# Last FFN: first layer by columns, with each tile's expert weights streamed in

## The chip, the cores and the metric

One core of one Trainium2 chip runs the whole program. The metric is the device time of one execution in microseconds (us); the median of the runs shown stands for the kernel.

## The reference

Two attention layers and two mixture-of-experts FFNs on 16 x 256 = 4096 tokens of width 128. The change is in the last FFN, which computes, with 8 experts, 256 hidden values and the 2 best experts of each token:

```python
logits = flat @ Wr.T
weights, ids = jax.lax.top_k(logits, K)
weights = jax.nn.softmax(weights, axis=-1)
h = jnp.einsum('nc,efc->nef', flat, W1)
val, gate = (h[..., :F], h[..., F:])
act = val * jax.nn.silu(gate)
expert_outputs = jnp.einsum('nef,ecf->nec', act, W2)
out = jnp.einsum('nec,ne->nc', expert_outputs, router_weights)
```

## The kernel before

The program has five stages: linear attention, the first FFN with 64 experts, the second attention, the last FFN, and the sum of each token's two expert rows. Every engine has its own instruction list, and semaphores order them.

In the last FFN the tokens are first scattered by GpSimd into `rows1_in`, one region per expert, each row carrying its place for the way back. The work is cut into ND1 = 71 tiles of 128 rows, so that a tile belongs to one expert. VectorE lists the tiles: `tli[0:1, 0, t]` is the expert of tile t and `tli[0:1, 1, t]` its first row. The list is written in two parts (the semaphore `s_tiles` at 1 and 2), since the first EARLY = 40 tiles are known before the last group of tokens is routed. The weights of all 8 experts lie on the chip: `w1d` (2 MB, loaded once by SyncE, SP, at line 506 in the second attention) and `w2d` (1 MB, line 508).

For a tile t the engines do this:
- SP (`tile_in`, lines 522 to 524) reads the first row from `tli` into a register with `value_load` and issues the load of 128 rows into one of NQ1 = 4 slots of `xd`. `tile_after` (line 526) waits first until the tile four back has been turned (`s_xsTp`) and its places read (`s_dest`). Two loops over laps of four tiles, at lines 539 and 545, issue tiles 4 to 67; the first four tiles stand ahead of them and the last three behind.
- TensorE (PE) `d_in` (L1965) turns the tile into bank 0, and ScalarE (ACT) `d_in` (L916) copies it to `xdT`.
- PE `d_hidden` (L1969) multiplies with `xdT` as the stationary weights and the expert's 512 columns of `w1d` as the moving side; the result in bank 1 or 2 has tokens on partitions.
- ACT `d_silu` (L920) takes the gate half, VectorE (DVE) `d_act` (L1500) multiplies it with the value half into `ac`.
- PE `d_turn` (L1975) turns the two halves of `ac`, DVE `d_turn` (L1504) copies them to `acT`.
- PE `d_out` (L1983) multiplies `acT` with the expert's `w2d`, ACT `d_out` (L926) copies the result to one of four slots `yd`, and GpSimd (POOL) `tile_out` (L686) scatters it to `rows1_out` by `dest`, which DVE `d_dest` (L1508) has made. On the way POOL also scatters the rows of the last group of tokens (L666).

PE's order is written out by hand: at step t it issues the turn of tile t, the hidden layer of tile t + 2, the input turn of tile t + 4, and the output of tile t - 1. PE reads the expert's number into a register ahead of each hidden layer. The queues of ACT and DVE follow the same lags; `among` puts left-over work of the second attention and the router between the first tiles.

After the last tile SP waits for all scatters and loads the rows back (`choice`, L558); ACT and DVE sum them and SP stores the output.

The functions and the lines of SP's part that the diff touches:

```python
            def tile_in(t, q):
                row = sp.value_load(tli[0:1, 1, bass.ds(t, 1)], min_val=0, max_val=E1 * REG - P)
                sp.dma_start(xd[:, q, :], rows1_in[bass.ds(row, P), :]).then_inc(s_xs[q], 16)
...
            with sp.Fori(1, EARLY // NQ1) as lap:
                for q in range(NQ1):
                    tile_after(lap * NQ1 + q, q)
```

Of the kernel before, what the change touches and what calls it, by code (L numbers as in the profile page):

```python
# [25 lines left out]
ALU = mybir.AluOpType  # L26
# [12 lines left out]
GT = 4  # L39
# [35 lines left out]
ROUTED = 11  # L75
AHEAD = 2
NOW = 3
FILLS = 16 * 3
# [77 lines left out]
def build(nc, x, first_w, first_b, w1, b1t, w2, b2, second_w, W1t, W2t, out, const, masks, rope):  # L156
    with ExitStack() as ctx:
        def sb(name, shape, dt=F32):
            return ctx.enter_context(nc.sbuf_tensor("sb_" + name, shape, dt))

        def sem(name):
            return ctx.enter_context(nc.semaphore(name))
# [153 lines left out]

        w1d = sb("w1d", [P, E1, 2 * F1])
        w2d = sb("w2d", [P, E1, 2, P])
# [14 lines left out]
        dest = sb("dest", [P, ND1], U32)  # L333
        xdT = sb("xdT", [P, 2, P])
        sg = sb("sg", [P, 2, F1])
        ac = sb("ac", [P, 2, F1])
        acT = sb("acT", [P, 2, F1])
        yd = sb("yd", [P, NQ1, P])
# [52 lines left out]

        s_sg, s_ac, s_acTp = s_q, s_k, s_g
        s_acT, s_ydp, s_yd = (sem(n) for n in "s_acT s_ydp s_yd".split())
        s_choice, choice_from = s_w, 32 * NROUND
# [7 lines left out]
        scaled = [R[:].rearrange("p a j d -> p (a j) d")[:, i * GT:(i + 1) * GT] for i in range(2 * K0)]  # L402
        scaled += [PT[:, i].rearrange("p n c -> p (n c)")[:, 0:GT * P].rearrange("p (t d) -> p t d", d=P) for i in range(2)]

        block = ctx.enter_context(nc.Block())
# [21 lines left out]
        def stands_alone(eng):  # L427


            eng.sem_inc(s_step, 1)  # L430
# [7 lines left out]
        def _(sp):  # L438
# [55 lines left out]
            def fill(grp, i, h):  # L494
                g, p, r = grp.g, grp.par, i % RD
                if i == 0 and h == 0:
                    sp.wait_ge(s_parts, 96 * (g + 1))
                    sp.wait_ge(s_rl, g + 1)
                if after(g, 1) or i >= RD:
                    sp.wait_ge(s_st, 4 * (g * ND + i - RD) + 2 + 2 * h)  # L500
                if i < RD and not (at_first(g) and i < BY_HAND):
                    sp.dma_start(S[0:KR, :, 2 * r + h, :].bitcast(F32), RR[:].bitcast(F32)).then_inc(s_fill[h][r], 16)
                sp.dma_start(S[KR:KM, :, 2 * r + h, :].bitcast(F32), parts[p, :, :, 2 * i + h, :].rearrange("s d n -> d s n")
                             ).then_inc(s_fill[h][r], 16)
                if h == 0 and isinstance(g, int) and g == 1 and i == 4:
# [30 lines left out]
            sp.wait_ge(s_tiles, 1)  # L536
            for q in range(NQ1):
                tile_in(q, q)
            with sp.Fori(1, EARLY // NQ1) as lap:
                for q in range(NQ1):  # L540
                    tile_after(lap * NQ1 + q, q)
            for p in range(2):
                sp.wait_ge(s_scat1[p], 16 * GT * K1 * (NG // 2))
            sp.wait_ge(s_tiles, 2)
            with sp.Fori(EARLY // NQ1, ND1 // NQ1) as lap:
                for q in range(NQ1):
                    tile_after(lap * NQ1 + q, q)
            for q in range(ND1 % NQ1):
                tile_after(ND1 // NQ1 * NQ1 + q, q)

# [151 lines left out]
        def _(act):  # L702
# [210 lines left out]

            def d_in(t, p):
                act.wait_ge(s_xsTp, NPAIR + t + 1)
                act.activation(xdT[:, p], bank[0][:, 0:P], ACT.Copy).then_inc(s_xsT, 1)  # L916

            def d_silu(t, p):
                act.wait_ge(s_h, NPAIR + t + 1)
                act.activation(sg[:, p], bank[1 + p][:, F1:2 * F1], ACT.Silu).then_inc(s_sg, 1)  # L920
# [9 lines left out]
            raw_out(last, ND - 1)  # L930
            d_in(0, 0)
            d_in(1, 1)
            d_silu(0, 0)
            d_in(2, 0)
            d_silu(1, 1)
            d_in(3, 1)
            for t in range(ND1 + 1):
                if t + AHEAD < ND1:
                    d_silu(t + AHEAD, t % 2)
                if t + AHEAD + 2 < ND1:  # L940
                    d_in(t + AHEAD + 2, t % 2)
                if t in among:
                    among[t](last)
                if t:
                    d_out(t - 1, (t - 1) % 2)

# [11 lines left out]
        def _(dve):  # L958
# [538 lines left out]

            def d_act(t, p):
                dve.wait_ge(s_sg, ended + t + 1)
                dve.tensor_tensor(ac[:, p], bank[1 + p][:, 0:F1], sg[:, p], ALU.mult).then_inc(s_ac, 1)  # L1500
# [12 lines left out]
            divide(last, ND // 2 - 1)  # L1513
            for t in range(AHEAD + 1):
                d_dest(t)
            d_act(0, 0)
            d_act(1, 1)
            for t in range(ND1):
                d_turn(t, t % 2)
                if t + AHEAD + 1 < ND1:  # L1520
                    d_dest(t + AHEAD + 1)
                if t + AHEAD < ND1:
                    d_act(t + AHEAD, t % 2)
                if t in among:
                    among[t](last)
# [21 lines left out]
        def _(pe):  # L1547
# [410 lines left out]

            pe.wait_ge(s_w2c, 96)
            pe.wait_ge(s_tiles, 1)  # L1960
# [17 lines left out]
            def d_out(t, p, e):  # L1978
                pe.wait_ge(s_acT, t + 1)
                if t >= 2:  # L1980
                    pe.wait_ge(s_yd, t - 1)
                for c in range(2):
                    last = pe.matmul(bank[6 + p][:, 0:P], acT[:, p, c * P:(c + 1) * P],  # L1983
                                     w2d[:, bass.ds(e, 1), c, :].rearrange("p o n -> p (o n)"), start=(c == 0), stop=(c == 1))
                last.then_inc(s_ydp, 1)
# [7 lines left out]
            d_in(1)  # L1993
            experts = deque([expert(0)])
            d_hidden(0, 0, experts[-1])
            turn_values(last, ND // 2 - 1)
            d_in(2)
            experts.append(expert(1))
            d_hidden(1, 1, experts[-1])
            d_in(3)  # L2000
            for t in range(ND1 + 1):
                if t < ND1:
                    d_turn(t, t % 2)
                if t + AHEAD < ND1:
                    if t + AHEAD == EARLY:
                        pe.wait_ge(s_tiles, 2)
                    experts.append(expert(t + AHEAD))
                    d_hidden(t + AHEAD, t % 2, experts[-1])
                if t + AHEAD + 2 < ND1:
                    d_in(t + AHEAD + 2)  # L2010
                if t:
                    d_out(t - 1, (t - 1) % 2, experts.popleft())
                if t in among:
                    among[t](last)
# [62 lines left out]
```

## Time and profile before

| | us |
|---|---|
| median of 3 runs | 918.56 (916.23 to 919.37) |
| profiled execution | 924.1 |
| its span, first to last instruction | 922.1 |
| mean granted PE clock over the span | 0.907 |
| PE busy | 754.0 (82%) |
| DVE busy | 604.9 (66%) |
| ACT busy | 409.9 (44%) |
| POOL busy | 365.0 (40%) |

Starts are counted from the beginning of the span. Busy time is that of instructions that compute; register loads, branches, semaphore waits and the issuing of DMAs are not in it, so a queue such as SP's shows only as the starts and lengths of the DMAs that it issues. A float32 matmul is recorded as two passes, each with its own load of the stationary weights; a turn (transpose) is one pass. Records of consecutive matmuls overlap, since they are pipelined: the distance from one start to the next tells what each costs.

### The profile page before, as it was taken

What the parts mean: (1) busy time and instruction counts of PE and PEld (TensorE: products, weight loads), DVE (VectorE), ACT (ScalarE), POOL (GpSimd) and SP (SyncE); (2) the same over time, 40 slices, a digit from 0 to 9 for tenths busy, and PEclk for the clock granted to TensorE, in tenths of its full rate; (3) what the DMA queues carried; (4) which work ended last, traced back from release to release, by engine and by line L of the source; (5) the groups of instructions that cost most, each with busy time, mean ns of one, the idle gap of its engine ahead of it and who ended that gap; (6) DMA issues with size and microseconds to landing.
All of it is one profiled execution on the core that took longest, in us unless ns stands there. A gap on an engine that the chain in (4) does not pass through costs nothing.

```text
span 922.1 us, 19936 instructions
## 1 busy us (share of the span) xinstructions
PE 754.0 (82%) x6280; PEld 521.6 (57%) x6280; DVE 604.9 (66%) x2071; ACT 409.9 (44%) x987; POOL 365.0 (40%) x483
## 2 busy tenths in 40 slices
PE   6888888853999951588999999999999898999980
PEld 2565666532444430366766666776777675666650
DVE  4568777773555542566677778787777774855546
ACT  3356545532111122245555555554555454445544
POOL 2254443333333215770053544445030304676660
PEclk9899788975899985669999999999999999999995
DMA  9999200000799921835765675757464501233218
GB/s 205 292 387 405 80 13 12 13 12 23 212 342 341 342 65 35 213 110 155 259 169 167 156 181 145 188 140 175 131 174 132 154 23 50 81 94 85 74 54 273
DMA packets 117344, 142.08 MB, mean 154 GB/s; under 512 B 11106, under 2 KB 75624, under 8 KB 116998
## 3 DMA queue, kind: packets, MB, share of 16 engines
q1 hardware_dynamic: 107686, 123.53, 46.5%
q0 software_dynamic: 8416, 16.86, 6.4%
q8 instruction: 51, 0.84, 0.4%
q10 hardware_dynamic: 1152, 0.52, 0.2%
q14 instruction: 39, 0.32, 0.1%
HBM read 72.36 MB, written 44.83 MB: 127 GB/s over the span
## 4 chain that ended last, share of the span: by engine, by line
PE 57%; DVE 19%; DMA 8%; ACT 7%; issue 6%; POOL 1%; SPq 1%; DVEq 0%; ACTq 0%; POOLq 0%
PE banks L1830 6%; PE banks L1969 6%; DMA sb_S<-sb_mT 4%; PE bank L1744 4%; PE bank L1983 3%; PE bank L1871 3%; DVE sb_mx L1302 3%; PE bank L1856 3%; PE bank L1612 3%; PE banks L1832 3%; DVE sb_hT L1168 2%; PE bank L1858 2%; ACT sb_gT L806 2%; PE bank L1857 2%; PE bank L1975 1%
## 5 line engine op out<-in xcount | busy, mean ns | idle before, releaser
L1302 DVE TENSOR_REDUCE sb_mx<-banks 128x3 f32<-128x384 f32 x256 | 139.5, 556 | 80.1 <-PE banks L1832 76.2
L877 ACT ACTIVATE sb_PT<-bank 128x384 f32<-128x384 f32 x256 | 122.5, 489 | 132.6 <-PE bank L1858 128.8
L1830 PE MATMUL banks<-sb_S 120*128 120x256 f32 x512 | 129.0, 336 | 11.8 <-DMA sb_S<-parts 7.0
L1856 PE MATMUL bank<-sb_S 122*128 122x256 f32 x256 | 104.2, 407 | 13.5 <-DMA sb_S<-sb_mT 12.4
L649 POOL DMA_INDIRECT sb_R<-slots_out,sb_gidx x96 | 96.8, 1008 | 34.0 <-issue 26.8
L666 POOL DMA_INDIRECT rows_in<-sb_xg,sb_srow x64 | 63.0, 985 | 90.8 <-DVEq L1395 73.4
L1830 PEld LDWEIGHTS banks<-sb_S 120*128 120x128 f32 x512 | 82.6, 203 | 26.9 <-issue 14.5
L686 POOL DMA_INDIRECT rows_out<-sb_yd,sb_dest x71 | 69.0, 972 | 37.6 <-DVE sb_dest L1508 25.1
L1969 PE MATMUL banks<-sb_w1d,sb_xdT 128*128 x142 | 74.8, 609 | 1.8 <-issue 1.0
L1832 PE MATMUL banks<-sb_maskq,sb_identb 128*128 128x256 bf16 x256 | 75.3, 294 | 0.0
L1858 PE MATMUL bank<-sb_maskk,sb_identb 128*128 128x256 bf16 x256 | 73.7, 288 | 0.0
L1857 PE MATMUL bank<-sb_S 122*128 122x256 f32 x256 | 72.7, 284 | 0.0
L1856 PEld LDWEIGHTS bank<-sb_S 122*128 122x128 f32 x256 | 50.7, 198 | 27.3 <-ACT sb_PT L877 13.7
L806 ACT ACTIVATE sb_gT<-sb_hT 128x512 f32<-128x512 f32 x32 | 20.1, 630 | 95.7 <-DVE sb_hT L1168 95.7
L1500 DVE TENSOR_TENSOR sb_ac<-banks,sb_sg 128x256 f32<-128x256 f32 x71 | 30.1, 424 | 44.2 <-ACT sb_sg L920 44.2
L627 POOL DMA_INDIRECT sb_xs<-xf_rows,sb_sid x32 | 32.1, 1005 | 62.5 <-PE bank L1719 30.0
L920 ACT ACTIVATE sb_sg<-banks 128x256 f32<-128x256 f32 x71 | 27.2, 383 | 61.4 <-PE banks L1969 61.4
L1857 PEld LDWEIGHTS bank<-sb_S 122*128 122x128 f32 x256 | 50.1, 196 | 7.0 <-issue 7.0
L584 POOL TENSOR_TENSOR sb_rs<-sb_ve,sb_mhalf 128x4 f32<-128x4 f32 (+1 forms) x32 | 33.3, 1042 | 43.0 <-DVE sb_ve L993 42.9
L572 POOL TENSOR_TENSOR sb_rs<-sb_ve,sb_mhalf 128x4 f32<-128x4 f32 x8 | 8.3, 1038 | 104.4 <-DVE sb_ve L993 104.4
L1612 PE MATMUL bank<-sb_Q,sb_K 128*64 128x64 f32 x768 | 38.9, 255 | 12.3 <-DVE sb_K L1056 10.9
L1983 PEld LDWEIGHTS bank<-sb_w2d,sb_acT 128*128 128x128 f32 x284 | 37.5, 192 | 20.0 <-issue 19.6
(323 smaller groups left out, 1724.2 us busy)
## 6 DMA issues: line engine op xcount, KB each, us to landing
sb_S<-sb_RR SPq DMA_DIRECT2D x60, 384.0 KB
rows_in<-sb_zrow SPq DMA_DIRECT2D x8, 2080.0 KB, 24.1
sb_w1r<-w SPq DMA_DIRECT2D x32, 512.0 KB, 6.1
sb_w2r<-w SPq DMA_DIRECT2D x32, 512.0 KB, 7.5
sb_S<-parts SPq DMA_DIRECT2D x128, 96.0 KB
parts<-sb_qkh SPq DMA_DIRECT2D x32, 256.0 KB
sb_xd<-rows_in SPq DMA_DIRECT2D x71, 65.0 KB, 1.9
parts<-sb_qkl SPq DMA_DIRECT2D x16, 256.0 KB
```

Of the source, the lines that this page charges most:

```text
L649: pool.indirect_dma_start(out=R[:, grp.par, t * K0 + k, :], out_offset=None, in_=slots_out[:, :], in_offset=bass.IndirectOffsetOnAxis(ap=g ...
L686: pool.indirect_dma_start(out=rows1_out[:, :], out_offset=bass.IndirectOffsetOnAxis(ap=dest[:, t:t + 1], axis=0), in_=yd[:, t % NQ1, :], i ...
L877: act.activation(PT[:, i % 2, n, :], bank[4 + n % 2][:, P:512], ACT.Exp, scale=SCORE_SCALE).then_inc(s_exp, 1)
L1302: dve.tensor_reduce(m[:, n // GB, n % GB], bank[n % GB][:].rearrange("p (c n) -> p c n", c=4)[:, 1:4, :], AX.X, ALU.max).then_inc(s_maxr, 1)
L1612: last = pe.matmul(bank[6 - lv % 2 if lv else 1][h * HB:(h + 1) * HB, t * HB:(t + 1) * HB], K[:, p, mine], Q[:, p, mine], start=True, stop ...
L1830: pe.matmul(bank[b][:, c * 2 * P:(c + 1) * 2 * P], SQ[0:KM, 2 * r + h, n0:n0 + P], keys, start=(c == 0), stop=False, skip_group_check=True)
L1832: pe.matmul(bank[b][:, P:3 * P], identb[:], maskq[:].rearrange("p a b -> p (a b)"), start=False, stop=True, skip_group_check=True).then_in ...
L1856: pe.matmul(bk[:, 0:2 * P], k1, q, start=True, stop=False, skip_group_check=True)
L1857: pe.matmul(bk[:, 2 * P:4 * P], k0, q, start=False, stop=False, skip_group_check=True)
L1858: last = pe.matmul(bk[:, P:3 * P], identb[:], maskk[:].rearrange("p a b -> p (a b)"), start=False, stop=True, skip_group_check=True)
L1969: pe.matmul(bank[1 + p][:], xdT[:, p], w1d[:, bass.ds(e, 1), :].rearrange("p o n -> p (o n)"), start=True, stop=True).then_inc(s_h, 1)
L1983: last = pe.matmul(bank[6 + p][:, 0:P], acT[:, p, c * P:(c + 1) * P], w2d[:, bass.ds(e, 1), c, :].rearrange("p o n -> p (o n)"), start=(c ...
```

## The change

The hidden layer is computed transposed. The expert's four blocks of 128 columns of the first layer are now PE's stationary weights, and the turned tile `xdT` is the moving side (128 columns). The result comes out with hidden units on partitions, as the second layer needs it, so that the turn of `ac` on PE, its copy on DVE and `acT` are dropped. `w1d` shrinks from all eight experts to four slots, and SP loads the 256 KB of a tile's expert for each of the 71 tiles, with a second `value_load`. The one load of 2 MB is dropped. SP's loops are written out, without the added semaphore steps between waits. Hidden results get three banks, `xdT`, `sg` and `ac` three slots, and the lead of the hidden layer grows from two tiles to three, that of the input turn from four to five.

```diff
-        w1d = sb("w1d", [P, E1, 2 * F1])
+        w1d = sb("w1d", [P, NQ1, 2 * F1])
...
-                if h == 0 and isinstance(g, int) and g == 1 and i == 4:
-                    sp.dma_start(w1d[:], W1t.rearrange("p (e n) -> p e n", e=E1)).then_inc(s_w2c, 16)
...
-            def tile_after(t, q):
-                sp.wait_ge(s_xsTp, NPAIR + t - NQ1 + 1)
-                stands_alone(sp)
-                sp.wait_ge(s_dest, t - NQ1 + 1)
-                stands_alone(sp)
-                tile_in(t, q)
+            def weights_in(t):
+                e = sp.value_load(tli[0:1, 0, bass.ds(t, 1)], min_val=0, max_val=E1 - 1)
+                sp.dma_start(w1d[:, t % NQ1], W1t.rearrange("p (e n) -> p e n", e=E1)[:, bass.ds(e, 1), :].rearrange("p o n -> p (o n)")
+                             ).then_inc(s_w1d[t % NQ1], 16)
...
+            for t in range(NQ1):
+                tile_in(t, t)
+                weights_in(t)
+            for t in range(NQ1, ND1 + 2):
+                if t == EARLY:
...
+                if t < ND1:
+                    sp.wait_ge(s_xsTp, NPAIR + t - NQ1 + 1)
+                    sp.wait_ge(s_dest, t - NQ1 + 1)
+                    tile_in(t, t % NQ1)
+                if t - 2 >= NQ1:
+                    sp.wait_ge(s_h, NPAIR + t - 2 - NQ1 + 1)
+                    weights_in(t - 2)
...
-            def d_turn(t, p):
-                dve.wait_ge(s_acTp, ended + t + 1)
-                dve.tensor_copy(acT[:, p], bank[4 + p][:, 0:F1]).then_inc(s_acT, 1)
...
-            def d_hidden(t, p, e):
+            def d_hidden(t):
+                pe.wait_ge(s_w1d[t % NQ1], w1d_from[t % NQ1] + 16 * (t // NQ1 + 1))
                 pe.wait_ge(s_xsT, NPAIR + t + 1)
-                pe.matmul(bank[1 + p][:], xdT[:, p], w1d[:, bass.ds(e, 1), :].rearrange("p o n -> p (o n)"), start=True, stop=True
-                          ).then_inc(s_h, 1)
+                for c in range(2 * F1 // P):
+                    last = pe.matmul(hidden_bank[t % DEEP][:, c * P:(c + 1) * P], w1d[:, t % NQ1, c * P:(c + 1) * P], xdT[:, t % DEEP],
+                                     start=True, stop=True)
+                last.then_inc(s_h, 1)
...
-            def d_turn(t, p):
+            def d_out(t, p):
+                e = expert(t)
                 pe.wait_ge(s_ac, ended + t + 1)
-                for c in range(2):
-                    last = pe.transpose(bank[4 + p][:, c * P:(c + 1) * P], ac[:, p, c * P:(c + 1) * P], ident)
-                last.then_inc(s_acTp, 1)
...
+            for t in range(ND1):
+                if t == EARLY:
+                    pe.wait_ge(s_tiles, 2)
+                d_out(t, t % 2)
+                if t + DEEP < ND1:
+                    d_hidden(t + DEEP)
+                if t + DEEP + 2 < ND1:
+                    d_in(t + DEEP + 2)
```

## Rows read from the trace of the kernel before

**Rows 1.** Windows of the middle of the last FFN: length, busy (count) by engine, clock, DMA.

```profile
840.00:880.00 40.00, 40.00 (x218) 26.70 (x217) 21.90 (x72) 19.92 (x72) 23.29 (x24) 1.00 0.29 77
```

**Rows 2.** Timeline of PE over one tile: start, us, line, x count.

```profile
852.05 0.61 PE L1983 MATMUL bank<-sb_w2d,sb_acT 128*128 x4
852.49 0.38 PE L1975 MATMUL bank<-sb_cst,sb_ac 128*128 128x128 f32 x2
852.71 1.02 PE L1969 MATMUL banks<-sb_w1d,sb_xdT 128*128 x2
853.57 0.27 PE L1965 MATMUL banks<-sb_cst,sb_xd 128*128 128x128 f32 x1
853.68 0.28 PE L1983 MATMUL bank<-sb_w2d,sb_acT 128*128 x1
```

**Rows 3.** Waits in the last FFN: us in total, times, longest.

```profile
ACT sb_sg L920 <- PE banks L1969: 61.4, 70, 1.9
```

**Rows 4.** Timeline of SP's queue: the first four tile loads, before any wait.

```profile
758.63 0.37 SPq L524 DMA_DIRECT2D sb_xd<-rows_in  x1
759.80 0.37 SPq L524 DMA_DIRECT2D sb_xd<-rows_in  x1
760.93 0.34 SPq L524 DMA_DIRECT2D sb_xd<-rows_in  x1
762.03 0.34 SPq L524 DMA_DIRECT2D sb_xd<-rows_in  x1
```

**Rows 5.** Timeline of SP's queue: two loads in the loop of line 545.

```profile
842.98 0.35 SPq L524 DMA_DIRECT2D sb_xd<-rows_in  x1
844.50 0.34 SPq L524 DMA_DIRECT2D sb_xd<-rows_in  x1
```

**Rows 6.** Longest wait of SP's queue, 760 to 896 us: total, times, longest.

```profile
SPq L430 <- DVE sb_dest L1508: 15.3, 21, 5.4
```

**Rows 7.** Eight passes of 128 columns with eight weight loads, and PE's next start.

```profile
776.96 1.06 PE L1905 MATMUL banks<-sb_wc,sb_attT 128*128 128x128 f32 x8
777.86 0.38 PE L1975 MATMUL bank<-sb_cst,sb_ac 128*128 128x128 f32 x2
```

**Rows 8.** Waits, 440 to 480 us: the only one of PE on a transfer.

```profile
PE bank L1856 <- DMA sb_S<-sb_mT: 1.5, 2, 1.0
```

**Rows 9.** Timeline of DVE: the first places.

```profile
771.48 0.47 DVE L1508 SCALAR_TENSOR_TENSOR sb_dest<-sb_xd,sb_tl 128x1 uint32<-128x1 f32 x3
```

**Rows 10.** DMA issues: x count, KB each, median us from issue to landing.

```profile
sb_w1r<-w SPq DMA_DIRECT2D x32, 512.0 KB, 6.1
...
sb_X<-x SPq DMA_DIRECT2D x1, 256.0 KB, 2.8
```

**Rows 11.** Timeline: the last tiles, up to the load of the results.

```profile
892.04 1.02 PE L1969 MATMUL banks<-sb_w1d,sb_xdT 128*128 x2
...
893.11 0.38 ACT L920 ACTIVATE sb_sg<-banks 128x256 f32<-128x256 f32 x1 [0.80 <-PE banks L1969]
...
893.52 0.42 DVE L1500 TENSOR_TENSOR sb_ac<-banks,sb_sg 128x256 f32<-128x256 f32 x1 [0.77 <-ACT sb_sg L920]
...
893.57 0.61 PE L1983 MATMUL bank<-sb_w2d,sb_acT 128*128 x4
...
894.22 0.28 ACT L926 ACTIVATE sb_yd<-bank 128x128 f32<-128x128 f32 x1 [0.39 <-PE bank L1983]
...
897.21 0.97 POOL L686 DMA_INDIRECT rows_out<-sb_yd,sb_dest  x1 [0.30 <-issue]
...
898.49 0.97 POOL L686 DMA_INDIRECT rows_out<-sb_yd,sb_dest  x1 [0.30 <-issue]
...
900.73 7.11 SPq L558 DMA_DIRECT2D sb_S<-rows_out  x8
```

**Rows 12.** Windows of the first attention: length, busy of PE first, clock after POOL.

```profile
80.00:86.00 6.00, 4.05 (x70) 2.94 (x68) 5.79 (x18) 2.16 (x5) 2.35 (x5) 1.00 1.03 403
...
206.00:212.00 6.00, 2.21 (x30) 1.62 (x30) 2.87 (x4) 2.25 (x5) 3.36 (x7) 0.50 0.14 44
```

More of the change, by code:

```diff
@@ L18 @@
-from collections import deque
 from contextlib import ExitStack
@@ L76 @@
 AHEAD = 2
+DEEP = 3
 NOW = 3
@@ L333, in build @@
         dest = sb("dest", [P, ND1], U32)
[L334 to L337, printed above, removed]
+        xdT = sb("xdT", [P, DEEP, P])
+        sg = sb("sg", [P, DEEP, F1])
+        ac = sb("ac", [P, DEEP, F1])
         yd = sb("yd", [P, NQ1, P])
@@ L390, in build @@
         s_xmore, s_place, s_dest = (sem(n) for n in ("s_xmore", "s_place", "s_dest"))
-        s_sg, s_ac, s_acTp = s_q, s_k, s_g
-        s_acT, s_ydp, s_yd = (sem(n) for n in "s_acT s_ydp s_yd".split())
+        s_sg, s_ac = s_q, s_k
+        s_w1d0, s_ydp, s_yd = (sem(n) for n in "s_w1d0 s_ydp s_yd".split())
+        s_w1d, w1d_from = [s_w1d0, s_g, s_beta, s_xb], [0, NG, NG, NG]
         s_choice, choice_from = s_w, 32 * NROUND
@@ L403, in build @@
         scaled += [PT[:, i].rearrange("p n c -> p (n c)")[:, 0:GT * P].rearrange("p (t d) -> p t d", d=P) for i in range(2)]
+        hidden_bank = [bank[1], bank[2], bank[4]]
         block = ctx.enter_context(nc.Block())
@@ L536, in _ @@
             sp.wait_ge(s_tiles, 1)
[L537 to L549, printed above, removed]
+            for t in range(NQ1):
[3 more added lines that the diff above has]
+                if t == EARLY:
+                    for p in range(2):
+                        sp.wait_ge(s_scat1[p], 16 * GT * K1 * (NG // 2))
+                    sp.wait_ge(s_tiles, 2)
+                if t < ND1:
[5 more added lines that the diff above has]
+                    weights_in(t - 2)
             out_t = out.rearrange("(t p) d -> p t d", p=P)
@@ L912, in _, with d_in, d_silu @@
             last = Group(NG // 2 - 1, 1, 0)
-            def d_in(t, p):
+            def d_in(t):
                 act.wait_ge(s_xsTp, NPAIR + t + 1)
-                act.activation(xdT[:, p], bank[0][:, 0:P], ACT.Copy).then_inc(s_xsT, 1)
-            def d_silu(t, p):
+                act.activation(xdT[:, t % DEEP], bank[0][:, 0:P], ACT.Copy).then_inc(s_xsT, 1)
+            def d_silu(t):
                 act.wait_ge(s_h, NPAIR + t + 1)
-                act.activation(sg[:, p], bank[1 + p][:, F1:2 * F1], ACT.Silu).then_inc(s_sg, 1)
+                act.activation(sg[:, t % DEEP], hidden_bank[t % DEEP][:, F1:2 * F1], ACT.Silu).then_inc(s_sg, 1)
             def d_out(t, p):
@@ L930, in _ @@
             raw_out(last, ND - 1)
[L931 to L941, printed above, removed]
+            d_in(0)
+            d_in(1)
+            for t in range(DEEP):
+                d_silu(t)
+                d_in(t + 2)
+            for t in range(ND1):
+                if t + DEEP < ND1:
+                    d_silu(t + DEEP)
+                if t + DEEP + 2 < ND1:
+                    d_in(t + DEEP + 2)
                 if t in among:
                     among[t](last)
-                if t:
-                    d_out(t - 1, (t - 1) % 2)
+                d_out(t, t % 2)
             act.wait_ge(s_gsub, 2)
@@ L1496, in late_names, with d_act @@
                 dve.sem_inc(s_gsub, 1)
-            def d_act(t, p):
+            def d_act(t):
                 dve.wait_ge(s_sg, ended + t + 1)
-                dve.tensor_tensor(ac[:, p], bank[1 + p][:, 0:F1], sg[:, p], ALU.mult).then_inc(s_ac, 1)
-            def d_turn(t, p):
-                dve.wait_ge(s_acTp, ended + t + 1)
-                dve.tensor_copy(acT[:, p], bank[4 + p][:, 0:F1]).then_inc(s_acT, 1)
+                dve.tensor_tensor(ac[:, t % DEEP], hidden_bank[t % DEEP][:, 0:F1], sg[:, t % DEEP], ALU.mult).then_inc(s_ac, 1)
             def d_dest(t):
@@ L1513, in _ @@
             divide(last, ND // 2 - 1)
-            for t in range(AHEAD + 1):
+            for t in range(NQ1):
                 d_dest(t)
-            d_act(0, 0)
-            d_act(1, 1)
+            d_act(0)
+            d_act(1)
+            d_dest(NQ1)
+            d_act(2)
             for t in range(ND1):
[L1519 to L1523, printed above, removed]
+                if t + DEEP + 2 < ND1:
+                    d_dest(t + DEEP + 2)
+                if t + DEEP < ND1:
+                    d_act(t + DEEP)
                 if t in among:
@@ L1957, in _ @@
             last = Group(NG // 2 - 1, 1, 0)
-            pe.wait_ge(s_w2c, 96)
+            pe.wait_ge(s_w2c, 80)
             pe.wait_ge(s_tiles, 1)
@@ L1982, in d_out @@
                 for c in range(2):
-                    last = pe.matmul(bank[6 + p][:, 0:P], acT[:, p, c * P:(c + 1) * P],
+                    last = pe.matmul(bank[6 + p][:, 0:P], ac[:, t % DEEP, c * P:(c + 1) * P],
                                      w2d[:, bass.ds(e, 1), c, :].rearrange("p o n -> p (o n)"), start=(c == 0), stop=(c == 1))
@@ L1993, in _ @@
             d_in(1)
-            experts = deque([expert(0)])
-            d_hidden(0, 0, experts[-1])
+            d_hidden(0)
             turn_values(last, ND // 2 - 1)
             d_in(2)
-            experts.append(expert(1))
-            d_hidden(1, 1, experts[-1])
+            d_hidden(1)
             d_in(3)
[L2001 to L2012, printed above, removed]
+            d_hidden(2)
+            d_in(4)
+            for t in range(ND1):
+                if t == EARLY:
+                    pe.wait_ge(s_tiles, 2)
+                d_out(t, t % 2)
+                if t + DEEP < ND1:
+                    d_hidden(t + DEEP)
+                if t + DEEP + 2 < ND1:
+                    d_in(t + DEEP + 2)
                 if t in among:
```

2 lines of the change are left out of this document (removed).

## The prediction

> **What bounds the kernel now.** I read the windows of the last FFN first. In the forty microseconds from 840 on PE is busy for all of them at a granted clock of 1.00, ACT and DVE for half [rows 1]. PE is the bound of this stage, and the view of waits agrees: what ACT's gates wait for, 70 times in 71, is PE's hidden layer [rows 3]. The timeline of PE over one tile then gives the price of each part by the distances between starts [rows 2]: output 0.44 (four passes of 0.11), turn of `ac` 0.22, hidden layer 0.86, input turn 0.11, in all 1.63 us from 852.05 to 853.68. So much speaks for the change, whose visible part shortens PE's list.
>
> The second reading is of a queue that no busy share shows: SP's, which loads the tiles. Its first four loads stand behind one another with no wait between them in the code. Their starts lie 1.17, 1.13 and 1.10 apart, and only 0.34 to 0.37 of that is the issue itself [rows 4]. The rest, about 0.77, goes into reading the row number into a register, checking it and making the address; SP does these one after the other, and the next read begins when the issue is over. In the loop it is 1.52 from one load to the next [rows 5], in a stretch for which the view of SP's waits lists none. Its longest wait in the whole stage, on the places, sums to 15.3 us of 136 [rows 6]. So SP at one load a tile is already busy for most of PE's 1.63.
>
> **The change part by part.**
>
> *PE, turn removed.* 0.22 a tile less. DVE's copy `acT` goes too, but DVE is at half load and off the path.
>
> *PE, hidden layer by columns.* Four float32 matmuls of 128 columns are eight passes, each with its own weight load. The nearest row has just this form: eight passes with eight loads took 0.90 until PE's next start [rows 7]; at the 0.11 of the output's passes it is 0.88 [rows 2]. I take 0.88, against 0.86 before; the loads hide beside the passes. PE's tile becomes 0.44 + 0.88 + 0.11 = 1.43 us, 0.20 less than before. The register read of the expert's number is only moved on PE, where today it lies under the passes that are queued ahead of it, since PE has no idle time with it [rows 1]; if PE idles, it lies under that.
>
> *SP, a second load per tile.* This is the term that decides. Every tile now has two register reads and two issues on the one queue. A weight load has the same steps as a tile load (read, check, address, issue), and I price it by the three distances of rows 4, 1.13 on average: 2.27 for both. Three semaphore waits a tile remain. The loop of before, with two waits, steps around them and loop arithmetic, costs 1.52 - 1.13 = 0.39 more than the straight code [rows 4, 5], most of which goes with the loop. The waits' own cost is between 0 and 0.39; I take 0.05, because the straight form is the nearer row. SP's tile: 2.32 us, bounds 2.20 (two of the shortest distance, free waits) to 2.66.
>
> 2.32 is above PE's 1.43, and SP's list has no slack to hide it in. SP comes to be behind everyone: the hidden layer and the input turn four tiles back, which it waits for, were fed two to four of its own laps earlier, so its waits are always satisfied. From some tile on, every hidden layer waits for its weights. Queued behind that wait on PE are the next input turn and the next output; ACT, DVE and POOL then wait for PE at SP's pace, and all of them have room (POOL at 1.28 from scatter to scatter [rows 11]).
>
> *Where it starts.* SP starts at the same moment, but now issues eight loads rather than four before its first wait: 758.6 + 8 x 1.13 = 767.7, ahead of the first places, which DVE has at 771.7 [rows 9]. Then come tile 4 (issue at about 772.5), tile 5 (773.6), tile 6 (774.7), the weights of tile 4 (775.9), and from there one pair each 2.32. The weights of tile 68 are issued 64 pairs later, 775.9 + 148.5 = 924.4; tiles 69 and 70 need only weights, 1.13 each, so the last issue is at 926.6.
>
> *Landing.* The trace has no 256 KB load beside these tiles. The one of `X` at the start took 2.8 us, a 512 KB load in a crowded queue 6.1 [rows 10]. I take 2.8, since 256 KB per 2.32 us crowds nothing (110 GB/s, where 403 were moved [rows 12]); bounds 1.9 (the tile's own 65 KB, by the median in the same view) to 6.1, and this counts once, at the end. The last hidden layer starts at 929.4, against 892.04 [rows 11]: 37.4 later.
>
> *The tail.* Before, 8.69 us lie between the last hidden layer's start and the loading of the results (892.04 to 900.73 [rows 11]), with POOL some scatters behind. After: eight passes 1.06 [rows 7], gate 0.05 + 0.38, product 0.03 + 0.42, output 0.1 + 0.65 until the copy starts, copy 0.28, scatter 0.1 later, 2.24 from its start to SP's load: 5.3 us, since POOL now has no backlog. That gives back 3.4. SP loads the results at 934.7, 34.0 later than before; the final sum behind it is untouched.
>
> *The 2 MB load dropped* at line 506. PE's only wait for a transfer around it, 1.5 us in forty, belongs to another tile, the shifted maxima [rows 8]. I take 0; bounds -1.5 and 0, for what that transfer might have been held up by it.
>
> *Slots, banks and leads.* Three banks and three slots with a lead of three tiles are at least what the two with a lead of two were; 0, hidden under SP's pace.
>
> **Sum.** +34.0 on a profiled execution of 924.1 us (span 922.1), so 958.1 there. The profiled execution lies 5.5 above the median of the runs, 918.56; on the median I get 952.6, say 953.
>
> **A rule beside the row.** The Trainium skill, page "DMA: Bandwidth & Descriptors", section "Latency and other measured facts", puts the floor of a register load from memory at about 0.6 us and says that the compiler unrolls it by four to spread that cost. It speaks against this change, which puts two on one queue per tile. With the rows' issue of 0.34 it would make 0.94 a load, 1.88 a tile, and as an estimate 918.6 + 34.0 - 64 x 0.44 = 924. The trace shows 0.77 beside the issue, with the address work in it [rows 4], and the sum goes by that.
>
> **The rivals.**
>
> *Faster: SP keeps up and PE sets the pace.* Then 66 tiles save 0.20 each, 13.5 us, and the median is 905. POOL's 1.28 would still be below PE's 1.43. For it: the stage is bound by PE today [rows 1]. Against it: SP would have to issue a load every 0.72, and the shortest distance in the trace is 1.10 [rows 4]. The point from which the change loses is where 64 pairs cost 34.0 less than in my sum, 2.32 - 0.53 = 1.79 a tile, 0.9 a load. Nothing in the rows is that short. Chance 0.05; no change, within 0.3% (about what a measurement of this kernel can tell from none), needs just that 1.79: 0.02. Slower by less than I say, by the short register load of the paragraph above, 924: 0.03.
>
> *Slower still: PE loses its clock.* PE would be idle for 0.9 of 2.32 us, busy for 62%. At 67% the first attention was granted 1.00, at 37% 0.50 [rows 12]. At the lower of the two levels, 1.2 GHz, PE's tile is 2 x 1.43 = 2.86, longer than SP's, and 64 tiles cost 0.54 more each: 987. Against it: 62% lies by the row with 1.00; and a PE that has fallen behind SP is busy throughout, as where it had 1.00 [rows 1], and catches up at 1.43 a tile. Chance 0.04.
>
> *The transfers set the pace.* Four slots allow a landing of 4 x 2.32 less the hidden layer, some 8 us, before they do; even 6.1 stays below. It would add 3 us at the end and is inside the range.
>
> **How the numbers follow.** SP sets the pace and the price is near the straight-line distances: 0.86. Its own range: 2.20 gives -7.7, landing 1.9 another -1; 2.50 gives +11.5, a landing of 6.1 another +3. I give 942 to 968, which leaves out the faster rival, the clock's and the worst waits (2.66, 975). Slower by over 0.3% has 0.93 (0.86 + 0.04 + 0.03), the same 0.02, faster 0.05.
>
> **What would show it right or wrong.** Right: SP's issues alternate between `xd` and `w1d` at 1.1 to 1.2 us and hardly wait; hidden layers are 2.3 us apart, and PE's idle time there is put down to the transfer into `w1d`; PE's busy share between 800 and 900 falls to six or seven tenths; eight passes of line 1969's successor take 0.88 to 0.90; the last FFN ends some 34 us later and everything before 765 and behind SP's load of the results is as it was. Wrong: a distance between two of SP's issues under 0.9; PE full throughout at 1.43 a tile; the granted clock at 0.5 over the stage with PE full; or POOL, ACT or DVE full while SP waits.

## The result and the profile after

The changed kernel takes 957.51 us (median of 10 runs, 953.96 to 965.83) where the kernel before, run beside it, took 919.76 (10 runs, 916.23 to 925.17). The ratio is 1.0403, 95% interval 1.0368 to 1.0437: slower, by 37.8 us, with 953 (942 to 968) predicted. The profiled execution has a span of 956.1 us against 922.1.

The windows of the last FFN come first, as they did before (length, busy time and count of PE, PEld, DVE, ACT, POOL, then granted clock, DMA share, GB/s):

```profile
840.00:880.00 40.00, 28.32 (x213) 24.86 (x212) 9.46 (x34) 12.10 (x51) 16.23 (x18) 1.00 0.57 167
880.00:920.00 40.00, 30.84 (x232) 27.32 (x233) 9.47 (x34) 12.38 (x52) 16.61 (x18) 1.00 0.56 166
```

PE was busy for all of the middle window [rows 1]; now it is for 71% of that window and 77% of the next, at the same clock of 1.00. ACT, DVE and POOL are at less than half. So no engine of the columns is full, and the bound has to be looked for where no busy share is shown. The waits of 760 to 935 us (in total, times, longest) say what PE lacks:

```profile
ACT sb_sg L920 <- PE banks L1966: 72.4, 47, 2.8
...
PEld banks L1966 <- DMA sb_w1d<-W1t: 31.9, 40, 2.0
PE banks L1966 <- DMA sb_w1d<-W1t: 24.0, 36, 1.8
...
PEld bank L1966 <- DMA sb_w1d<-W1t: 13.6, 17, 1.7
...
PE bank L1966 <- DMA sb_w1d<-W1t: 10.3, 15, 1.6
```

Gates still wait for hidden layers, as in [rows 3], but hidden layers now wait for their weights. A transfer can be late because it is slow or because it is issued late. The list of transfers (queue, count, KB each, median us from issue to landing) answers the first:

```profile
sb_w1d<-W1t SPq DMA_DIRECT2D x71, 256.0 KB, 3.0
...
sb_xd<-rows_in SPq DMA_DIRECT2D x71, 65.0 KB, 2.4
```

3.0 us to landing with four slots is not slow when a slot comes round every 4 x 2.3 us. The timeline of SP's queue (start, length, line) answers the second; the first lines are the opening of the stage, the last its middle:

```profile
756.45 0.37 SPq L528 DMA_DIRECT2D sb_w1d<-W1t  x1
757.58 0.34 SPq L524 DMA_DIRECT2D sb_xd<-rows_in  x1
758.69 0.34 SPq L528 DMA_DIRECT2D sb_w1d<-W1t  x1
759.79 0.34 SPq L524 DMA_DIRECT2D sb_xd<-rows_in  x1
...
848.98 0.34 SPq L524 DMA_DIRECT2D sb_xd<-rows_in  x1
850.09 0.34 SPq L528 DMA_DIRECT2D sb_w1d<-W1t  x1
851.27 0.34 SPq L524 DMA_DIRECT2D sb_xd<-rows_in  x1
852.38 0.34 SPq L528 DMA_DIRECT2D sb_w1d<-W1t  x1
853.55 0.34 SPq L524 DMA_DIRECT2D sb_xd<-rows_in  x1
```

The issues alternate. In mid-stage they are 1.11 and 1.17 apart, and a tile takes 2.28 us; in the opening, where nothing is waited for, they are 1.10 to 1.13 apart. That SP does not wait can be seen in its own list of waits, 755 to 935 us:

```profile
SPq L555 <- DMA rows_out<-sb_yd,sb_dest: 11.7, 1, 11.7
SPq L545 <- DVE sb_dest L1502: 2.6, 1, 2.6
SPq L527 <- PE banks L1966: 2.1, 8, 0.3
SPq L527 <- PE bank L1966: 1.1, 5, 0.3
SPq L523 <- PE banks L1960: 0.2, 1, 0.2
```

The first is the end of the stage, the second its start; what is left in between is 3.4 us, where the waits for the places alone had 15.3 before [rows 6]. PE follows at SP's pace; its timeline (start, length, line, and in brackets the idle time before and what ended it) over one tile:

```profile
850.79 1.16 PE L1966 MATMUL banks<-sb_xdT,sb_w1d 128*128 128x128 f32 x8 [0.81 <-DMA sb_w1d<-W1t]
851.78 0.27 PE L1960 MATMUL banks<-sb_cst,sb_xd 128*128 128x128 f32 x1
851.89 0.64 PE L1976 MATMUL bank<-sb_w2d,sb_ac 128*128 x4
853.08 1.16 PE L1966 MATMUL bank<-sb_xdT,sb_w1d 128*128 128x128 f32 x8 [0.55 <-DMA sb_w1d<-W1t]
```

Hidden layer, next turn, output, and then nothing until weights land: 2.29 us from one hidden layer to the next, where a tile took 1.63 [rows 2]. The turn of `ac` is gone, and PE spends what it saved, and more, waiting. The last tiles, on all engines:

```profile
920.27 2.56 SPq L528 DMA_DIRECT2D sb_w1d<-W1t  x3
...
926.17 1.06 PE L1966 MATMUL banks<-sb_xdT,sb_w1d 128*128 128x128 f32 x8
...
927.30 0.97 POOL L686 DMA_INDIRECT rows_out<-sb_yd,sb_dest  x1 [0.33 <-issue]
...
928.65 0.97 POOL L686 DMA_INDIRECT rows_out<-sb_yd,sb_dest  x1 [0.38 <-issue]
...
932.47 0.97 POOL L686 DMA_INDIRECT rows_out<-sb_yd,sb_dest  x1 [0.30 <-issue]
...
934.72 2.92 SPq L558 DMA_DIRECT2D sb_S<-rows_out  x5
```

SP loads the results at 934.72, where before it was 900.73 [rows 11]: 34.0 later, and this is the whole of the difference of the two spans, 956.1 - 922.1. The stage itself grew by more. From SP's first tile load to its load of the results it took 142.1 us before (758.63 to 900.73) and takes 179.4 now (755.28 to 934.72), 37.3 more, close to the 37.8 between the medians.

### The profile page after: what moved, and what is told of

Its sections match the earlier page's. It is cut to its first block, busy times and chain, and to the rows that moved or that the text cites. A ratio compares the mean times of both kernels' runs of the same rounds, so it can differ in the third digit from the quotient of the medians.

```text
span 956.1 us, 20580 instructions
## 1 busy us (share of the span) xinstructions
PE 753.6 (79%) x6564; PEld 551.1 (58%) x6564; DVE 580.1 (61%) x2000; ACT 402.5 (42%) x987; POOL 365.7 (38%) x483
## 4 chain that ended last, share of the span: by engine, by line
PE 46%; DVE 17%; DMA 12%; issue 8%; ACT 7%; SPq 6%; POOL 2%; ACTq 0%; DVEq 0%; POOLq 0%
PE banks L1825 6%; DMA sb_w1d<-W1t 5%; DMA sb_S<-sb_mT 4%; PE bank L1739 4%; PE bank L1851 3%; PE bank L1866 3%; DVE sb_mx L1300 3%; PE banks L1827 3%; PE bank L1607 2%; DVE sb_hT L1166 2%; PE bank L1853 2%; PE bank L1852 2%; ACT sb_gT L806 2%; SPq L527 2%; PE banks L1966 2%
## 5 line engine op out<-in xcount | busy, mean ns | idle before, releaser
L1966 PE MATMUL banks<-sb_xdT,sb_w1d 128*128 128x128 f32 x384 | 55.6, 288 | 24.3 <-DMA sb_w1d<-W1t 24.0
L1966 PEld LDWEIGHTS banks<-sb_xdT,sb_w1d 128*128 128x128 f32 x384 | 47.2, 194 | 31.9 <-DMA sb_w1d<-W1t 31.9
L1498 DVE TENSOR_TENSOR sb_ac<-banks,sb_sg 128x256 f32<-128x256 f32 x48 | 20.3, 424 | 73.8 <-ACT sb_sg L920 73.8
L920 ACT ACTIVATE sb_sg<-banks 128x256 f32<-128x256 f32 x48 | 18.4, 384 | 72.4 <-PE banks L1966 72.4
L1976 PE MATMUL bank<-sb_w2d,sb_ac 128*128 x284 | 46.0, 285 | 2.2 <-DVE sb_ac L1498 1.3
```

The lines of the kernel that those rows point to most:

```text
L1966: last = pe.matmul(hidden_bank[t % DEEP][:, c * P:(c + 1) * P], w1d[:, t % NQ1, c * P:(c + 1) * P], xdT[:, t % DEEP], start=True, stop=True)
```

## The experiments

The theory: SP's list sets the pace. Each tile costs it two register reads with their bounds check and two issues, one after the other, and neither the bytes nor the slots matter. The rivals: the transfers (bytes, landing, slots), PE's own register read of the expert, and the new order of waits. Every diff is against the changed kernel unless it says otherwise.

**One read less.** The weights' expert is `t % E1`, so the choice of the expert is left out.

```diff
 def weights_in(t):
-    e = sp.value_load(tli[0:1, 0, bass.ds(t, 1)], min_val=0, max_val=E1 - 1)
-    sp.dma_start(w1d[:, t % NQ1], W1t...[:, bass.ds(e, 1), :]...
+    sp.dma_start(w1d[:, t % NQ1], W1t...[:, t % E1, :]
```

> The changed kernel with the weight load's register read left out: tile t takes the first-layer weights of expert t mod 8, so the choice of the expert is left out in that layer; the transfers stay (71 of 256 KB). Theory (SP's own work sets the pace): a weight load then costs SP about 0.4 us in place of 1.15, a tile 1.6 in place of 2.34, and the time is 957.5 - 64 x 0.74 = 910 (906 to 916). Rival (the transfers into w1d set the pace, as PE's waits on them read): nothing changes, 957 (953 to 961), hidden layers still 2.3 us apart.

Measured: 923.37 us, ratio 1.0036 [1.0008, 1.0064]. SP's timeline:

```profile
851.40 0.34 SPq L524 DMA_DIRECT2D sb_xd<-rows_in  x1
851.78 1.22 SPq L527 DMA_DIRECT2D sb_w1d<-W1t  x1
853.81 0.34 SPq L524 DMA_DIRECT2D sb_xd<-rows_in  x1
854.20 0.43 SPq L527 DMA_DIRECT2D sb_w1d<-W1t  x1
855.45 0.34 SPq L524 DMA_DIRECT2D sb_xd<-rows_in  x1
```

With the same transfers and one read less, 34 of the 38 us are gone: the bytes did not cost them. The weights now go out 0.38 behind the tile, and a quiet tile takes 1.64, as expected. But the time missed its range by 7 us. Some issues are long (1.22 here, which makes that tile 2.41), SP waits now and then, and the mean over all tiles is 1.87. Besides, 1.64 is no faster than PE was before [rows 2], so 910 was too low for that pace in any case.

**A quarter of the bytes.** Three quarters of each tile's first-layer weights are left out from tile 4 on.

```diff
 def weights_in(t):
     e = ...
+    n = 2 * F1 if t < NQ1 else 2 * F1 // 4
-    sp.dma_start(w1d[:, t % NQ1], ...
+    sp.dma_start(w1d[:, t % NQ1, 0:n], ...
```

> The changed kernel, but from tile 4 on only the first 128 of the 512 columns of the first layer's weights are loaded (64 KB for 256 KB; three quarters of the weights are left out), with all register reads and issues kept. Theory (SP's own work sets the pace): the time stays, 957 (953 to 961), SP's issues 1.1 to 1.2 us apart. Rival (the transfers set the pace): a quarter of the bytes, PE is no longer held, about 905 to 920.

Measured: 956.98 us, 1.0391 [1.0336, 1.0447]. A quarter of the bytes gives nothing back; the rival that the transfers set the pace falls.

**One read more**, of a value that nothing uses.

```diff
 def weights_in(t):
+    sp.value_load(tli[0:1, 0, bass.ds(t, 1)], min_val=0, max_val=E1 - 1)
     e = ...
```

> The changed kernel with one more register read in each weight load, its value unused; the bytes and the issues stay. Theory (SP's own work sets the pace): read, check and bound add 0.5 to 0.6 us to each of 66 tiles, 957.5 + 36 = 994 (988 to 1000). Rival (the transfers set the pace): 957 (953 to 961).

Measured: 992.93 us, 1.0776 [1.0727, 1.0825]: 35.4 more than the change. SP's timeline:

```profile
851.86 0.33 SPq L524 DMA_DIRECT2D sb_xd<-rows_in  x1
853.54 0.33 SPq L529 DMA_DIRECT2D sb_w1d<-W1t  x1
854.70 0.33 SPq L524 DMA_DIRECT2D sb_xd<-rows_in  x1
```

The weights' load is now 1.68 behind the tile's, where it was 1.11. The tile shown takes 2.84, the median tile 2.81, which is 0.53 more than in the change. A read with its bounds check costs that much, and all of it shows in the time (35.4 us over 66 tiles are 0.54 each).

**One read for both loads.** The row number holds the expert in its upper bits, so the second read becomes a shift.

```diff
 def tile_in(t, q):
     row = ...
+    rows[t] = row
     ...
 def weights_in(t):
-    e = sp.value_load(tli[0:1, 0, bass.ds(t, 1)], min_val=0, max_val=E1 - 1)
+    e = (rows.pop(t) >> 12).with_bounds(min_val=0, max_val=E1 - 1)
```

> The changed kernel with one register read per tile: the expert is taken from the row number that SP already holds (row divided by the 4096 rows of a region). Same result, same transfers. Theory (SP's own work sets the pace): a tile costs SP about 1.15 + 0.6 = 1.75 us, the time is 957.5 - 64 x 0.59 = 920 (914 to 926), about the kernel before. Rival (the transfers set the pace): 957 (953 to 961).

Measured: 927.56 us, 1.0078 [1.0054, 1.0102]. SP's timeline:

```profile
852.26 0.33 SPq L527 DMA_DIRECT2D sb_xd<-rows_in  x1
852.82 0.33 SPq L531 DMA_DIRECT2D sb_w1d<-W1t  x1
853.97 0.33 SPq L527 DMA_DIRECT2D sb_xd<-rows_in  x1
```

The quiet tile is 1.71, against 1.75 expected, and again the time is above its range (by 1.6), through longer distances between. Thirty microseconds come back with the full work still done.

**Half of the weights from ACT.** ACT reads the expert and issues the load for odd tiles, four tiles ahead, behind a gate.

```diff
 (SP)
-    if t - 2 >= NQ1:
+    if t - 2 >= NQ1 and t % 2 == 0:
 (ACT) def d_silu(t):
     ...
+    n = t + NQ1
+    if n < ND1 and n % 2:
+        ...
+        e = act.value_load(tli[0:1, 0, bass.ds(n, 1)], min_val=0, max_val=E1 - 1)
+        act.dma_start(w1d[:, n % NQ1], W1t...[:, bass.ds(e, 1), :]...
```

> The changed kernel with the weights of every odd tile from tile 5 on read and issued by ACT, behind its gate four tiles earlier; the same bytes, the same number of register reads and issues in all. Theory (SP's own work sets the pace): SP has three loads per two tiles, 1.75 us a tile, ACT 0.93 + 0.57 = 1.5; with the stalls that the run with one read per tile showed on top, 927 (920 to 934). Rival (transfers, or the number of issues whoever makes them, set the pace): 957 (953 to 961).

Measured: 938.65 us, 1.0213 [1.0185, 1.0242], above the range. ACT's timeline shows why:

```profile
853.58 0.38 ACT L920 ACTIVATE sb_sg<-banks 128x256 f32<-128x256 f32 x1 [1.74 <-PE banks L1973]
854.27 0.34 ACTq L926 DMA_DIRECT2D sb_w1d<-W1t  x1
854.66 0.28 ACT L916 ACTIVATE sb_xdT<-banks 128x128 f32<-128x128 f32 x1 [0.70 <-issue]
```

The read and the issue stand between the gate and the copy of the next input. The copy comes 0.70 later for them, and the view of waits puts 23.6 us in 33 such gaps. Part of SP's list went to an engine with room, but ahead of work that PE waits for. That this delay makes up the whole of the miss was not tried by a run of its own.

**Eight slots, weights issued right behind the tile**, with reads and issues as in the change.

```diff
+NW = 8
-w1d = sb("w1d", [P, NQ1, 2 * F1])
+w1d = sb("w1d", [P, NW, 2 * F1])
...
-if t - 2 >= NQ1:
-    sp.wait_ge(s_h, NPAIR + t - 2 - NQ1 + 1)
-    weights_in(t - 2)
+if t >= NW:
+    sp.wait_ge(s_h, NPAIR + t - NW + 1)
+weights_in(t)
```

> The changed kernel with eight slots of first-layer weights in place of four, each tile's weights issued right behind its tile load, two tiles earlier; register reads, issues and bytes as in the change. Theory (SP's own work sets the pace): 957 (952 to 961), steady distance 2.28 us a tile. Rival (a landing that four slots are too few to cover sets the pace): 905 to 930.

Measured: 959.7 us, 1.0425 [1.0395, 1.0455]. Slots and lead are not the bound.

**Eight slots and one read**, the read without its bounds check (the run above and the one-read run together).

```diff
-row = sp.value_load(tli[0:1, 1, bass.ds(t, 1)], min_val=0, max_val=E1 * REG - P)
+row = sp.value_load(tli[0:1, 1, bass.ds(t, 1)]).with_bounds(min_val=0, max_val=E1 * REG - P)
```

> Eight slots, one register read per tile (the expert is the row number divided by the 4096 rows of a region) and no bounds check on it; same result. Theory (SP's own work set the pace): SP's tile falls to about 1.45 us, no more than PE's 1.45 to 1.55 as the run without the read showed it, and the eight slots cover the landing that four did not cover there; about 1.6 us a tile with stalls, 927.6 - 64 x 0.23 = 913 (905 to 919), below the kernel before (920.3 in the last comparison). Rival (the column form costs PE or the DMA queues more than the turn did, so that it cannot win): 920 to 930.

Measured: 917.08 us, 0.9984 [0.9963, 1.0005]: level with the kernel before. PE's timeline:

```profile
851.37 0.27 PE L1964 MATMUL banks<-sb_cst,sb_xd 128*128 128x128 f32 x1
851.75 0.71 PE L1980 MATMUL bank<-sb_w2d,sb_ac 128*128 x4
```

The output starts 0.38 behind the input turn, where 0.11 had done in the change; the wait is put down to "issue", and in between PE reads the expert's number. The view of waits has 15.3 us in 35 such gaps of the weight load (line 1980). Not all of them hold PE up: the kernel before has 19.6 us in 67 gaps of the same kind (its line 1983) with PE busy throughout. But the late start of the output does: what SP's pace had hidden is now on the path. The next run says how much of it.

**The same, with PE's read ahead**: PE reads the next tile's expert behind the hidden layer, ahead of the input turn's wait, also without the bounds check.

```diff
 (against the run above)
-def d_out(t, p):
-    e = expert(t)
+def d_out(t, p, e):
...
...
-    return pe.value_load(tli[0:1, 0, bass.ds(t, 1)], min_val=0, max_val=E1 - 1)
+    return pe.value_load(tli[0:1, 0, bass.ds(t, 1)]).with_bounds(min_val=0, max_val=E1 - 1)
...
-    d_out(t, t % 2)
+    d_out(t, t % 2, e)
     if t + DEEP < ND1:
         d_hidden(t + DEEP)
+    if t + 1 == EARLY:
+        pe.wait_ge(s_tiles, 2)
+    if t + 1 < ND1:
+        e = expert(t + 1)
```

> The kernel with eight slots and one unchecked register read per tile on SP, and PE's own read of the expert's number moved from just ahead of the output layer to behind the hidden layer, ahead of the wait of the next input turn, without its bounds check; same result. Theory: there PE's register read, no longer hidden once SP keeps up, cost 15.3 us of issue waits ahead of the output layer; without them PE's tile comes to 1.45 to 1.55 in place of 1.7, and the time is 917 - 8 = 909 (904 to 913). Rival (the scatters' landing or POOL hold the tiles at 1.7 anyway): 915 to 919.

Measured: **911.49 us, 0.9929 [0.9903, 0.9954]**: 0.7% faster than the kernel before, clear of the noise, though the gain is small. Windows and PE's timeline:

```profile
840.00:880.00 40.00, 39.29 (x340) 38.25 (x339) 15.13 (x52) 19.23 (x79) 25.21 (x27) 1.00 0.79 239
```

```profile
842.11 1.06 PE L1970 MATMUL banks<-sb_xdT,sb_w1d 128*128 128x128 f32 x8
843.01 0.27 PE L1964 MATMUL banks<-sb_cst,sb_xd 128*128 128x128 f32 x1
843.12 0.61 PE L1979 MATMUL bank<-sb_w2d,sb_ac 128*128 x4
843.56 1.06 PE L1970 MATMUL banks<-sb_xdT,sb_w1d 128*128 128x128 f32 x8
```

PE is full again, with 340 matmuls in the window where the change had 213. A tile is 0.90 + 0.11 + 0.44 = 1.45 us, which is the forecast's 1.43 for PE. The stage as a whole does not reach it: its 70 distances from tile load to tile load average 121.2 / 70 = 1.73. So about 6.5 us are gained, where the forecast's faster rival, PE at its own pace throughout, had 13.5.

**PE's read ahead alone**, without its bounds check, in the change as it was.

> The changed kernel with PE's register read moved behind the hidden layer and unchecked, as in the fastest variant, and nothing else. Theory: while SP sets the pace PE's read is hidden, 957 (953 to 961). Rival (PE's read is part of the loss in the changed kernel too): 945 to 952.

Measured: 958.24 us, 1.0421 [1.0378, 1.0465]. The edit that was worth 5.6 us between the last two runs (917.08 to 911.49; 5.0 by the ratios) is worth nothing while SP sets the pace.

**The kernel before with SP's loops written out**, to see whether the loop of line 545 cost it anything.

```diff
 (against the kernel before)
-with sp.Fori(1, EARLY // NQ1) as lap:
-    for q in range(NQ1):
-        tile_after(lap * NQ1 + q, q)
...
+for t in range(NQ1, ND1):
+    ...
+    tile_in(t, t % NQ1)
```

> The kernel before with SP's two loops of tile loads written out, without the added semaphore steps, and nothing else changed; same result. Theory: SP at one load a tile (1.2 us straight, 1.5 in the loop) is not the bound before, PE at 1.63 is; 919, no change within 0.4%. Rival (the loop's 1.95 us at every lap's end already holds tiles back): 911 to 916.

Measured: 918.78 us, 0.9999 [0.9979, 1.0018]. SP's wait for the places rose from 15.3 us [rows 6] to 40.4, so the straight code is cheaper, but SP only waits longer: it was not the bound before, and writing out its loop is no part of the loss.

**What makes the longer distances?** Two runs look for what the run with one read less had missed. The first gives it eight slots:

> The run without the weight load's register read (tile t takes expert t mod 8 in the first layer; the choice of the expert is left out there), with eight slots of weights in place of four, issued right behind the tile. Theory: of the 13 us by which that run missed its 910, PE's 14 us of waits on the transfers are taken by the slots, PE's exposed register read stays: about 917 (913 to 920). Rival (SP's stalls alone made the miss): 923 as with four slots.

Measured: 923.51 us, 1.004 [1.0018, 1.0061], as without: the slots are not it. The second gives it a quarter of the bytes:

> The choice of the expert (tile t takes expert t modulo E1) and, from tile 4 on, three quarters of each tile's first-layer weights are left out. Open from the run without the second read: its SP distances were 1.63 us in quiet stretches, but every few tiles one was 2.2 to 2.9, some with an issue of 0.9 to 1.5 us in place of 0.43, and that cost it some 0.15 us a tile. If the bytes in flight hold SP's issue up (four times as many queued as it takes now), a quarter of them should take the long issues away: none over 0.6 us between 800 and 880, and the time falls from 923 to 915 (911 to 918). Rival: the long distances have nothing to do with the bytes moved: they stay, at the same spacing of 11 to 14 us, and the time stays 922 (919 to 926).

Measured: 919.0 us, 0.9998 [0.9977, 1.002], between the two expectations, at the lower edge of the rival's range. SP's timeline:

```profile
836.40 0.34 SPq L524 DMA_DIRECT2D sb_xd<-rows_in  x1
836.79 1.02 SPq L528 DMA_DIRECT2D sb_w1d<-W1t  x1
```

The long issues are still there (1.02 here, 1.09 and 1.36 further on), with a quarter of the bytes in flight. So the bytes don't make them. The bytes may account for some 4 us of the time, but the two intervals overlap. What makes the long issues was not found, and stays open.

**All runs side by side.** If the whole difference arises in this stage, then the time from SP's first tile load to its last must move with the total. Both ends stand in each run's tile view of `xd` (758.6 and 885.5 before); the last column is the ratio less one, times 919 us.

| kernel | first to last tile load | against 126.9 | by the ratio |
|---|---|---|---|
| before | 126.9 | | |
| the change | 163.9 | +37.0 | +37.0 |
| one read more | 197.9 | +71.0 | +71.3 |
| a quarter of the bytes | 165.0 | +38.1 | +35.9 |
| eight slots | 165.6 | +38.7 | +39.1 |
| PE's read ahead alone | 163.8 | +36.9 | +38.7 |
| half from ACT | 142.7 | +15.8 | +19.6 |
| one read for both | 131.4 | +4.5 | +7.2 |
| one read less | 131.2 | +4.3 | +3.3 |
| one read less, eight slots | 133.1 | +6.2 | +3.7 |
| one read less, a quarter | 126.8 | -0.1 | -0.2 |
| before, loops written out | 124.8 | -2.1 | -0.1 |
| eight slots, one read | 125.6 | -1.3 | -1.5 |
| and PE's read ahead | 121.2 | -5.7 | -6.5 |

One column comes from one queue in one profiled execution, the other from the times of all runs; they agree within 4 us in every line. This places the loss in the stage. By itself it does not name SP, since through the four slots SP's loads follow whichever queue sets the pace, as they follow PE in the kernel before; SP is named by the runs with more and with fewer reads.

## Why the prediction was right, and where it was lucky

**The bound** was named rightly: SP's list, 86% of the chances. More and less of the suspected cost moved the time by +35 and -34 us, and bytes, slots and PE's read by nothing.

**SP's tile.** Predicted: twice 1.13 from the first four loads [rows 4] and 0.05 for the waits, 2.32. Measured: 2.28 in quiet stretches, and 2.21 in the change's own opening (757.58 to 759.79), without a wait. So the two loads were taken 0.06 too long, and the three satisfied waits, or what comes with them, cost 0.07. With the longer distances now and then, the mean of the 64 pairs is (920.27 - 770.31) / 64 = 2.34, tile 4's weights going out at 770.31. The term is right within 0.02, with small errors that offset each other.

**The start** was placed 5.6 us too late (tile 4's weights at 775.9). 3.3 of it is that the stage itself began at 755.3, not 758.6. That may not be put down to the dropped 2 MB load: the run with eight slots, which also drops it, began at 759.9, and the one with the loops written out, which keeps it, at 755.8. The other 2.3 is the wait for the first places, which ended sooner.

**The landing.** Predicted 2.8, measured 3.0. The last hidden layer starts 3.7 behind the last issue, at 926.17, since the last two weight loads come 1.1 apart and PE still has the tile before in hand.

**The tail was mis-sized**, and this is the one term of the sum whose reasoning failed: 5.3 us from the last hidden layer to the loading of the results, "since POOL now has no backlog". It was 934.72 - 926.17 = 8.55, as before (8.69). The estimate followed the last tile alone. But in both kernels ACT's list has the copy of a tile's output behind the gate of the tile three later, so that when the last hidden layer starts the scatters of the last five tiles are still to come: here from 927.30 to 932.47, before from 893.14 to 898.49. POOL takes them 1.27 to 1.35 apart, each behind the one before. The backlog is not a matter of who was slow earlier: with a third read, where SP is slowest, the tail is 8.66.

**The sum.** Against the forecast: start -3.3, first places -2.3, pairs +1.5, landing and queue +0.9, tail +3.2. These cancel to nothing, so the 34.0 us between the two profiled executions came out exact with terms that were off by up to 3.3. The mechanism can be trusted; the exactness was luck. Between the medians it is 37.8, and the 953 fell 4.5 short. The forecast took off 5.5 us, by which the profiled execution before lay above its median; the one after lies only 0.4 above its own (957.94 and 957.51). That the stage began 3.3 later in the profile before than in the one after is part of the same chance.

**PE's hidden layer.** 0.88 predicted; 0.90 in the run where PE is full, and 1.45 for the tile against 1.43. The register read on PE was costed at nothing, "under the passes that are queued ahead of it". In its new place that held while PE waited for SP. With eight slots and one read on SP it did not: the output of the rows shown starts 0.38 behind the input turn in place of 0.11, and moving the read, with its check dropped, gave 5.6 us back.

**The rivals.** SP keeping up needed a load every 0.72; the change's shortest steady distance is 1.11. The granted clock was 0.96 from 760 to 800, as in the kernel before (0.96 there too), and 1.00 in the three windows of 40 us behind that, so the rival of the clock did not come in. The point from which the change loses was put at 1.79 a tile; the two runs level with the kernel before have 125.6 / 70 = 1.79 and 126.8 / 70 = 1.81, and the kernel before itself 1.81.

**The short register load.** SP's queue shows more than its DMAs: the view of a source line lists the other steps too. These are the steps of the weights' register read in the change (count, shortest/median/longest in ns, first and last start):

```profile
L527 SPq TENSOR_LOAD <-sb_tli x71: 262/269/435, 755.7 to 921.8; - x71
L527 SPq FUSED_REGOPS  x71: 152/152/165, 756.0 to 922.1; - x71
L527 SPq SEQ_ASSERT  x71: 18/18/18, 756.2 to 922.3; - x71
```

The first is the read, 0.27 us. The other two are its bounds check: in the runs where the read is unchecked they do not stand at its line. The Trainium skill, page "DMA: Bandwidth & Descriptors", section "Latency and other measured facts", gives some 0.6 us as the floor of a register load. The trace does not agree for the read of `tli` here, 0.27; even with its check and the spaces between the steps it comes to 0.53, by the run with a third read. So the estimate of 924 had the read too long, and still came out too fast, since it took a load to be the read and the issue alone, 0.94. A load is 1.11 to 1.17 apart from the next: the check, the address and the spaces between the steps make the rest.

## What to carry to other kernels

A queue that only issues transfers has no busy share in the windows; read its load from the distances between its issues in a stretch without waits, and the price of each step from the view of its source line, and count each register read, bounds check and issue as work in series. Before a transfer per tile is added to such a queue, compare its new list with the tile of the engine that sets the pace, and take the second read out (one packed number for both addresses) rather than move it ahead of another engine's work. When the bound is lifted, look for what it had hidden: here PE's own register read, whose move was worth nothing before and 5.6 us after.

## What had not been expected

- The bounds check of a register read costs SP as much as the read. With one checked read a quiet tile of SP's took 1.71 us; without the check it took 1.43 again and again in the fastest run (850.84 and 852.27 are two tile loads). The difference, 0.28, is the check's, of the 0.53 that read and check cost together. The two runs also differ in the slots, which by themselves moved nothing.
- Some issues of SP take 0.5 to 2.4 us in place of 0.34 to 0.43. They come more often in the runs where SP is faster, whatever the bytes or the slots: of 142 issues none was longer than 0.5 with a third read, one with eight slots, two in the change and four with a quarter of the bytes, but twelve with one read less, thirteen with eight slots on top and ten with a quarter of the bytes on top. In the run with one read less the twelve add up to some 7.6 us over their usual 0.43. A second kind is regular: in the change, SP's next step comes 0.34 late about every 23 us (at 793.5, 816.8, 839.8 and 863.3), whichever step it is. What causes either was not found.
- The granted clock averaged 0.96 over windows of 40 us in which PE was busy to very different degrees: from 760 to 800 in the kernel before (90%) and in the change (80%), and from 840 to 880 with one read less and eight slots (92%) and with a third read (62%):

```profile
840.00:880.00 40.00, 24.98 (x180) 22.37 (x179) 7.80 (x28) 10.10 (x42) 14.49 (x16) 0.96 0.50 141
```

So the busy share alone does not explain the dips, and at the share that the forecast feared they were small.
